# Attention on head pairs: float32r stacks on two row tiles, two-bank score units, separate PSUM rings

## The chip, the cores and the metric

The kernel runs on one core of one Trainium2 chip. The time is device microseconds of one execution. TensorE (PE) multiplies, VectorE (DVE), ScalarE (ACT) and GpSimd (POOL) do the rest, SyncE (SP) issues most DMAs. Each engine works through its own queue in order; they meet through semaphores.

## The reference, cut to what matters

A layer of three parts over x of 16 batches, 1024 tokens, 256 features: half a mixture of experts, attention with 16 heads of 16 features, half a mixture of experts again. The change is in the attention alone:

```python
latent = (x @ W_k + x @ W_v) @ W_down_kv
k = latent @ W_up_k;  v = latent @ W_up_v;  q = x @ W_q        # 16 heads of 16
scores = einsum("bhqd,bhkd->bhqk", q, k) / sqrt(256)
scores = scores * exp(-0.01 * abs(t[:, None] - t[None, :]))
out = softmax(scores) @ v;  x = x + out @ W_o
```

## The kernel before, in words

`program` runs three stages on the same five queues: `m1` (expert layer), `att` (the class `Attention`), `m2` (expert layer). Only `Attention` and its constants change.

**The plan.** `order()` yields items such as ("S", n, t, u); every engine walks this one list and does its share of each item, so the list is the order of every queue. `prep_order`, `gather_order` and `norm_order` are lists too, mixed in a slot at a time: each `None` in them ends a slot.

**The decay** is a product of two exponentials where query and key are on known sides. So each head has q and k in two versions (side 0 and 1), and a 128x128 block on the diagonal is taken from one version and put right by a product with `Dm`.

**Preparation of a batch.** `gather` (eight indirect DMAs on GpSimd, L1267) and `add` (L1169) build the residual sum; statistics, `center`, `turn` (transposes), `latent`, eight `project` items in float32, `scale` and `part` (GpSimd and ScalarE in turn) split each projection in three bf16 parts, `send` (L925) writes them to memory, `stack` (L936 to L939) reads them back as 96 rows for one head: six products of parts laid one below another. Ten heads have a place.

**S units** (L1025, TensorE): scores of one query tile of 128 against 512 keys, in one bank. VectorE takes the maximum (L1209, L1211) and keeps the diagonal block with its decay in `Sd` (L1213). After a head, `max`, `mturn` and `msplit` turn minus the maximum into three bf16 rows, `msend` (L948, L951) puts them at rows 96 to 98 of `qst` by way of memory, and GpSimd subtracts the maximum from `Sd` (L1283). The scores run some eight heads ahead (`LEAD`).

**T units** (L1060): the same scores turned, keys on the partitions, 512 queries, with the maximum already subtracted by those rows; a diagonal block is a transpose of `Sd` (L1064). ScalarE takes the exponential (L1130).

**W** (L1075): four T units of four heads, times V, on four column tiles of bank 7; a column of ones gives the sum. `norm`, `oturn`, `out` finish a batch.

S units and all small products share banks 0 to 3 in turn, whether VectorE or ScalarE empties them; T units have banks 4 to 6.

## Time and profile before

| | us |
|---|---|
| three runs: median (lowest to highest) | 6583.63 (6565.72 to 6609.01) |
| profiled execution | 6604.06 |
| its span | 6602.2 |
| PE, DVE, ACT, POOL busy | 5661.6, 5016.7, 3520.2, 2646.4 |

The profiled execution lies 0.3% above the median. In the page's forty slices of 165 us the attention fills slices 8 to 33, PE at nine tenths or more and DVE at eight. A matmul's duration holds its end in the array, so durations of successive ones overlap; the distance of starts is what one costs.

### The profile page before, as it was taken

Reading aid. Unit: us, or ns where it says so; the run is one execution under the profiler, and the core shown is the slowest. Engines: PE = TensorE matmul, PEld = TensorE weight load, DVE = VectorE, ACT = ScalarE, POOL = GpSimd, SP = SyncE. Lnnn points to the kernel's source line nnn. Section 1 sums busy time; section 2 is a strip of 40 time slices with the busy share of each in tenths; the row PEclk is TensorE's granted clock in tenths of the full one; section 3 lists DMA queues with packets and bytes.
Section 4 is the critical chain, followed back from the end, with each engine's and each line's share of the span. In section 5 each row is a group of like instructions: output and inputs, shape, how many; then the busy total and the mean of one; then the engine's idle time right before and its main releaser. Section 6 shows DMA issues by size and latency. Waiting matters only on the chain.

```text
span 6602.2 us, 121797 instructions
## 1 busy us (share of the span) xinstructions
PE 5661.6 (86%) x35980; PEld 3322.4 (50%) x35980; DVE 5016.7 (76%) x16032; ACT 3520.2 (53%) x7120; POOL 2646.4 (40%) x3844
## 2 busy tenths in 40 slices
PE   5579994599999999999999999999999975499992
PEld 5468883244444444444444444443444445488871
DVE  7645554588888888888988888889888957555674
ACT  1134442266666666676766766766666641144430
POOL 6710002454354354453543543544534227500166
PEclk9999997699999999999999999999999975599996
DMA  5433332433333333333433433433333225333486
GB/s 175 162 98 104 105 104 84 107 94 99 87 111 95 98 102 91 109 96 93 112 97 86 119 94 95 114 93 101 96 89 92 77 80 180 130 105 104 139 264 215
DMA packets 575477, 742.26 MB, mean 112 GB/s; under 512 B 106482, under 2 KB 492660, under 8 KB 574836
## 3 DMA queue, kind: packets, MB, share of 16 engines
q1 hardware_dynamic: 525684, 600.18, 31.3%
q0 software_dynamic: 49152, 134.28, 6.4%
q8 instruction: 310, 5.08, 0.3%
q14 instruction: 331, 2.71, 0.1%
HBM read 440.77 MB, written 293.34 MB: 111 GB/s over the span
## 4 chain that ended last, share of the span: by engine, by line
PE 57%; DVE 26%; POOL 9%; issue 5%; DMA 1%; SPq 1%; ACT 1%; DVEq 0%; POOLq 0%; ACTq 0%
PE psum L347 11%; PE psum L1075 10%; PE psum L1025 8%; PE psum L1060 8%; POOL xs L618 7%; DVE at_mx L1209 7%; PE psum L364 5%; DVE at_mx L1211 5%; PE psum L1064 2%; DVE at_Sd L1213 2%; PE psum L1008 2%; DVE at_XR L1169 2%; PE psum L336 2%; PE psum L355 2%; PE psum L1048 1%
## 5 line engine op out<-in xcount | busy, mean ns | idle before, releaser
L1130 ACT ACTIVATE at_P<-psum 128x512 f32<-128x512 f32 x4096 | 2227.1, 601 | 994.1 <-PE psum L1060 560.2
L1025 PE MATMUL psum<-at_kst,at_qst 96*128 96x128 bf16 (+3 forms) x7424 | 1623.3, 293 | 228.7 <-DVE at_mx L1209 115.6
L1209 DVE TENSOR_REDUCE at_mx<-psum 128x1 f32<-128x512 f32 x2048 | 1397.0, 682 | 331.5 <-PE psum L1025 326.8
L1060 PE MATMUL psum<-at_qst,at_kst 99*128 99x384 bf16 (+3 forms) x5120 | 1497.6, 326 | 4.1 <-ACT at_P L1130 3.1
L1211 DVE TENSOR_REDUCE at_mx<-psum 128x1 f32<-128x384 f32 x2048 | 1114.2, 544 | 196.2 <-PE psum L1025 196.0
L1283 POOL TENSOR_TENSOR at_Sd<-at_Sd,at_m 128x128 f32<-128x128 f32 x2048 | 755.1, 405 | 1259.1 <-DVE at_m L1219 1240.7
L1075 PE MATMUL psum<-at_P,at_V 128*17 128x512 f32 x8192 | 1146.8, 621 | 0.0
L1060 PEld LDWEIGHTS psum<-at_qst,at_kst 99*128 99x128 bf16 x5120 | 461.3, 98 | 1219.0 <-issue 995.2
L1025 PEld LDWEIGHTS psum<-at_kst,at_qst 96*128 96x128 bf16 x7424 | 704.7, 100 | 674.3 <-DVE at_mx L1213 180.9
L1267 POOL DMA_INDIRECT at_xT<-ys,at_yib x256 | 243.8, 953 | 848.4 <-DMA at_gab<-table 723.7
L1213 DVE CUSTOM_DVE_ANT_0 at_Sd<-psum,at_Dm 128x128 f32<-128x128 f32 x2048 | 566.8, 277 | 0.0
L1064 PE MATMUL psum<-at_ident,at_Sd 128*128 128x128 f32 x2048 | 562.9, 275 | 0.0
L630 POOL DMA_INDIRECT m2Y<-ys,m2yi x256 | 246.7, 964 | 612.1 <-DMA ys<-m2X 503.3
L347 PE MATMUL psum<-m2wgu,m2xgT 128*128 x1632 | 429.3, 398 | 4.3 <-issue 3.5
L1277 POOL TENSOR_TENSOR at_qf<-at_qf,at_pt 128x512 f32<-128x512 f32 x256 | 295.8, 1163 | 320.5 <-ACT at_pt L1115 320.0
L347 PE MATMUL psum<-m1wgu,m1xgT 128*128 x1584 | 416.3, 398 | 0.3 <-issue 0.3
L1277 POOL TENSOR_TENSOR at_pt<-at_qf,at_pt 128x512 bf16<-128x512 f32 x256 | 295.8, 1164 | 168.7 <-ACT at_pt L1115 167.6
L1273 POOL TENSOR_TENSOR at_qf<-at_qf,at_decn 128x512 f32<-128x512 f32 x128 | 163.4, 1277 | 456.3 <-ACT at_qf L1106 456.3
L1115 ACT ACTIVATE at_pt<-at_qf 128x512 bf16<-128x512 f32 x512 | 321.6, 629 | 37.7 <-DMA parts<-at_pt 26.4
L347 PEld LDWEIGHTS psum<-m2wgu,m2xgT 128*128 128x128 f32 x1632 | 291.0, 190 | 58.1 <-issue 8.7
L618 POOL DMA_INDIRECT xs<-m2X,m2idx x256 | 248.2, 969 | 176.1 <-DVE m2idx L445 98.8
L1064 PEld LDWEIGHTS psum<-at_ident,at_Sd 128*128 128x128 f32 x2048 | 288.7, 141 | 59.8 <-issue 5.0
(247 smaller groups left out, 8208.0 us busy)
## 6 DMA issues: line engine op xcount, KB each, us to landing
parts<-at_pt SPq DMA_DIRECT2D x768, 128.0 KB
at_qst<-parts SPq DMA_DIRECT2D x1536, 64.0 KB
at_kst<-parts SPq DMA_DIRECT2D x256, 192.0 KB
m2X<-xs SPq DMA_DIRECT2D x272, 128.0 KB, 2.1
ys<-m2X SPq DMA_DIRECT2D x272, 128.0 KB, 1.7
m1X<-xs SPq DMA_DIRECT2D x264, 128.0 KB, 2.1
ys<-m1X SPq DMA_DIRECT2D x264, 128.0 KB, 1.7
at_kst<-parts SPq DMA_DIRECT2D x256, 128.0 KB
```

Of the source, the lines that this page charges most:

```text
L347: ins = e.matmul(gu, self.xgT[:, j % 3, p, 128 * (k // 3):128 * (k // 3) + 128], self.wgu[q][:, k // 3, bass.ds(expert[j] * 512, 512)], st ...
L618: e.indirect_dma_start(self.xs, bass.IndirectOffsetOnAxis(ap=self.idx[:, xb, t, k:k + 1], axis=0), self.X[:, xb, t, :], None).then_inc(sel ...
L1025: ins = e.matmul(to[:, col - 512 * u:col - 512 * u + ln], self.qst[0:96, s, side, 128 * t:128 * t + 128], self.kst[0:96, s, 1 - side, key: ...
L1060: ins = e.matmul(to[:, col:col + ln], self.kst[0:99, s, side, 128 * kb:128 * kb + 128], self.qst[0:99, s, 1 - side, q0:q0 + ln], start=Tru ...
L1064: ins = e.transpose(to[:, 128 * (kb % 4):128 * (kb % 4) + 128], self.Sd[:, self.slot[n, kb], :], self.ident[:])
L1075: e.matmul(V[32 * hh:32 * hh + 17, :], self.V[:, b % 2, kb, (4 * g + hh) % H, :], self.P[:, i % NP, :], start=(kk == 0), stop=(kk == 7)).t ...
L1130: e.activation(self.P[:, i % NP, :], bank[4 + i % 3], ACT.Exp).then_inc(self.t_exp.sem, 1)
L1209: e.tensor_reduce(mx[:, 0:1], of, op=ALU.max, axis=AX.X).then_inc(self.by_dve.sem, 1)
L1211: e.tensor_reduce(mx[:, 1:2], of[:, 0:384], op=ALU.max, axis=AX.X)
L1213: e.tensor_tensor_reduce(out=self.Sd[:, self.slot[n, t], :], in0=of[:, 384:512], in1=self.Dm[:], scale=1.0, scalar=-3.0e38, op0=ALU.mult, ...
L1277: e.tensor_tensor(qf[:, v] if p == 0 else pt[:, v, 2, :], qf[:, v], pt[:, v, p, :], ALU.subtract).then_inc(self.part_lo.sem, 1)
L1283: e.tensor_tensor(sd, sd, self.m[:, n % 4, t:t + 1].to_broadcast([128, 128]), ALU.subtract).then_inc(self.shifted.sem, 1)
```

## The change

- Two heads make a pair. Their stacks are float32r, q and k as a high and a low part: three products of parts, 48 rows instead of 96. The first head has rows 0 to 47, the second rows 64 to 111; the maximum has two rows (high and low) behind, opposite rows of ones. Three pairs have a place.
- A score unit is 1024 columns in two banks: for o from 0 to 6 the columns of two query tiles, for o = 7 the eight diagonal blocks. VectorE alone empties it, with one maximum over eight blocks of 128, or one product with `Dm`; then `fold` takes the maxima of the diagonal blocks. It owns banks 0 to 3 as two units.
- A `step` is one score unit of one head and two T units of the other half's head, the pieces of both issued in turn. The scores run 22 steps ahead.
- All other units, T among them, go round banks 4 to 6 and are emptied by ScalarE.
- Maxima go by pair: one transpose, two small copies on ScalarE, one subtraction on GpSimd, one write, four reads. GpSimd subtracts from `Sd` once a head, over 1024 elements.
- A projection is copied once; GpSimd scales both versions in one operation, ScalarE makes the high part (`hi`), GpSimd the low part (`lo`), and two DMAs send them. `hi` waits for `parts_out` of the projection before.
- W takes two heads by two halves of the queries, still four column tiles.
- The result is copied by ScalarE and added on GpSimd (`sum`).

```diff
-        self.qst, self.kst = sb("qst", [99, NS, 2, S], BF16), sb("kst", [99, NS, 2, S], BF16)
-        self.P, self.Sd = sb("P", [128, NP, 512]), sb("Sd", [128, NSD, 128])
+        self.qst, self.kst = sb("qst", [128, NS, 2, S], F32R), sb("kst", [128, NS, 2, S], F32R)
+        self.P, self.Sd = sb("P", [128, NP, 512]), sb("Sd", [128, 4, 8, 128])
...
+        self.qr, self.qs = sb("qr", [128, 512]), sb("qs", [128, 2, 512])
+        self.hl = sb("hl", [128, 2, 2, 512], F32R)
...
+        for s in range(-16 - LEAD, 16 * NPAIR + 4):
+            p, kb, half = s // 16, s % 16 // 2, s % 2
+            while after and after[0][0] <= s:
+                yield after.pop(0)[1]
+            if half and 0 < s - 1 <= 16 * NPAIR:
+                wp, wk = divmod((s - 1) // 2 - 1, 8)
+                yield ("W", wp, wk)
+                if wk == 7:
+                    late.append((wp, self.norm_order(wp)))
+            if s % 16 == 1 and 2 <= p + 2 < NPAIR:
+                while ahead and ahead[0][0] <= (p + 2) // 8:
+                    yield from advance(ahead)
+                yield ("stack", p + 2)
+            if late and (s % 2 == 0 or not ahead or s < 128 * (ahead[0][0] - 1)):
+                yield from advance(late)
+            elif ahead and s >= 128 * (ahead[0][0] - 1):
+                yield from advance(ahead)
+            z = s + 16 + LEAD
+            score = (2 * (z // 16) + z % 2, self.ORDER[z % 16 // 2]) if z < 16 * NPAIR else None
+            turn = (p, kb, 1 - half) if 0 <= s < 16 * NPAIR else None
+            if score or turn:
+                yield ("step", score, turn)
+            if folding:
+                yield ("fold", folding - 1)
+            folding = score[0] + 1 if score and score[1] == self.DIAG else 0
+            if score and z % 16 == 15:
+                yield ("max", z // 16)
+                yield ("sub", score[0])
+                after += [(s + 3, ("mturn", z // 16)), (s + 3, ("mlo", z // 16)), (s + 3, ("sub", score[0] - 1)), (s + 3, ("msend", z // 16))]
...
+            yield from (("project", b, i), None, ("scale", b, i), None, None, ("hi", b, i), None, ("lo", b, i), None, ("send", b, i))
...
+        yield from (None, ("norm", p), None, ("share", p))
...
+    def score_pieces(self, o):
+
+        if o == self.DIAG:
+            return [(128 * t, t, 128 * t, 128, 0) for t in range(8)]
+        runs = [(0, o, 128 * o + 128, 896 - 128 * o, 1), (896 - 128 * o, o + 1, 0, 128 * o + 128, 0)]
...
+                    dst = self.parts[b % 2, of, c, 8 * hf:8 * hf + 8].rearrange("h d v t -> (h d) v t")[:, :, 512 * ch:512 * ch + 512]
+                    e.dma_start(dst, self.hl[:, :, c, :].bitcast(F32)).then_inc(self.parts_out.sem, 16)
...
+                b, s = p // 8, p % NS
+                w.wait_ge(*self.ones_set.at(1))
+                w.wait_ge(*self.parts_out.at(32 * 8 * (b + 1)))
+                w.wait_ge(*self.ended(p - NS))
+                for hh in range(2):
+                    h = 2 * (p % 8) + hh
+                    for tile, of, part in ((self.kst, 1, (0, 1, 0)), (self.qst, 0, (0, 0, 1))):
+                        for r, c in enumerate(part):
+                            row = 64 * hh + 16 * r
+                            e.dma_start(tile[row:row + 16, s].bitcast(F32), self.parts[b % 2, of, c, h]).then_inc(self.stacked[s].sem, 16)
...
+                w.wait_ge(*self.m_parts.at(p + 1))
+                e.dma_start(self.mdram[z], self.mp[:, z].bitcast(F32)).then_inc(self.m_out.sem, 16)
+                w.wait_ge(*self.m_out.at(16 * (p + 1)))
+                for hh in (1, 0):
+                    for v in range(2):
+                        e.dma_start(self.qst[64 * hh + 48:64 * hh + 50, s, v, :].bitcast(F32).rearrange("c (t q) -> c t q", q=128),
+                                    self.mdram[z, 8 * hh:8 * hh + 8].rearrange("t c q -> c t q")).then_inc(self.m_rows[s].sem, 16)
...
+        def scores(n, o, z):
+            s, r = n // 2 % NS, 64 * (n % 2)
+            w.wait_ge(*self.stacked[s].at(192 * (n // 2 // NS + 1)))
+            w.wait_ge(*self.s_read.at(z - 1))
+            ins = None
+            for col, t, key, ln, side in self.score_pieces(o):
+                if ins:
+                    yield
+                ins = e.matmul(ps[:, 1024 * (z % 2) + col:1024 * (z % 2) + col + ln], self.qst[r:r + 48, s, side, 128 * t:128 * t + 128],
+                               self.kst[r:r + 48, s, 1 - side, key:key + ln], start=True, stop=True)
+            ins.then_inc(self.s_filled.sem, 1)
...
+        def turned(p, kb, hh):
+            s, r = p % NS, 64 * hh
+            w.wait_ge(*self.m_rows[s].at(64 * (p // NS + 1)))
...
+                a = self.unit["T", p, kb, hh, qh]
+                w.wait_ge(*self.taken.at(a - 2))
+                runs = self.turned_pieces(kb, qh)
+                for q0, ln, side in runs:
+                    ins = e.matmul(bank[4 + a % 3][:, q0 - 512 * qh:q0 - 512 * qh + ln], self.kst[r:r + 50, s, side, 128 * kb:128 * kb + 128],
+                                   self.qst[r:r + 50, s, 1 - side, q0:q0 + ln], start=True, stop=True)
+                    if q0 == runs[-1][0]:
+                        ins.then_inc(self.filled.sem, 1)
+                    yield
...
+            if kind == "step":
+                score, turn = at
+                if turn:
+                    p, kb, hh = turn
+                    a = self.unit["T", p, kb, hh, kb // 4]
+                    w.wait_ge(*self.shifted.at(2 * p + 2 - hh))
+                    w.wait_ge(*self.taken.at(a - 2))
+                    e.transpose(bank[4 + a % 3][:, 128 * (kb % 4):128 * (kb % 4) + 128], self.Sd[:, (2 * p + hh) % 4, kb, :], self.ident[:])
+                work = ([scores(*score, z)] if score else []) + ([turned(*turn)] if turn else [])
+                z += 1 if score else 0
+                while work:
+                    work = [g for g in work if next(g, 1) != 1]
...
+            if kind == "hi":
+                j = 8 * at[0] + at[1]
+                w.wait_ge(*self.scaled.at(j + 1))
+                w.wait_ge(*self.parts_out.at(32 * j))
+                e.activation(self.hl[:, :, 0, :], self.qs[:], ACT.Copy).then_inc(self.q_hi.sem, 1)
...
+            if kind == "mturn":
+                p = at[0]
+                w.wait_ge(*self.m_out.at(16 * (p - 1)))
+                e.activation(self.mp[:, p % 2, 0, :], of[0:16, 0:128], ACT.Copy, scale=-1.0)
+                e.activation(self.mT[:, p % 2, :], of[0:16, 0:128], ACT.Copy, scale=-1.0).then_inc(self.taken.sem, 1)
...
+            if kind == "step" and at[1]:
+                for qh in range(2):
+                    i, a = self.p_slot(*at[1], qh), self.unit["T", *at[1], qh]
+                    w.wait_ge(*self.filled.at(a + 1))
+                    w.wait_ge(*self.weighed.at(i - NP + 1))
+                    e.activation(self.P[:, i % NP, :], bank[4 + a % 3], ACT.Exp).then_inc(self.taken.sem, 1)
...
+            if kind == "step" and at[0]:
+                n, o = at[0]
+                p, hh = n // 2, n % 2
+                of = ps[:, 1024 * (z % 2):1024 * (z % 2) + 1024].rearrange("p (b k) -> p b k", k=128)
+                w.wait_ge(*self.s_filled.at(z + 1))
...
+                    e.tensor_tensor(self.Sd[:, n % 4], of, self.Dm[:].rearrange("p (o k) -> p o k", o=1).to_broadcast([128, 8, 128]),
+                                    ALU.mult).then_inc(self.s_read.sem, 1)
...
-                    e.tensor_tensor_reduce(out=self.Sd[:, self.slot[n, t], :], in0=of[:, 384:512], in1=self.Dm[:], scale=1.0, scalar=-3.0e38,
-                                           op0=ALU.mult, op1=ALU.max, accum_out=mx[:, 2:3]).then_inc(self.by_dve.sem, 1)
+                    w.wait_ge(*self.m_max.at(p - 1))
+                    e.tensor_reduce(self.mx[:, p % 2, hh, 8 * o:8 * o + 8], of, op=ALU.max, axis=AX.X).then_inc(self.s_read.sem, 1)
...
+            if kind == "fold":
+                n = at[0]
+                w.wait_ge(*self.s_read.at(16 * (n // 2) + 2 * self.ORDER.index(self.DIAG) + n % 2 + 1))
+                last_fold = own.end(e.tensor_reduce(self.mab[:, 1, 8 * (n % 2):8 * (n % 2) + 8], self.Sd[:, n % 4], op=ALU.max, axis=AX.X))
...
-                b, i, p, v = at
-                w.wait_ge(*self.part_hi.at(4 * (8 * b + i) + 2 * p + v + 1))
-                e.tensor_tensor(qf[:, v] if p == 0 else pt[:, v, 2, :], qf[:, v], pt[:, v, p, :], ALU.subtract).then_inc(self.part_lo.sem, 1)
...
+            if kind == "lo":
+                j = 8 * at[0] + at[1]
+                w.wait_ge(*self.q_hi.at(j + 1))
+                e.tensor_tensor(hl[:, :, 1, :], qs[:], hl[:, :, 0, :].bitcast(F32), ALU.subtract).then_inc(self.q_lo.sem, 1)
...
+                sd = self.Sd[:, n % 4]
+                e.tensor_tensor(sd, sd, self.m[:, p % 2, 8 * hh:8 * hh + 8].rearrange("p (t o) -> p t o", o=1).to_broadcast([128, 8, 128]),
+                                ALU.subtract).then_inc(self.shifted.sem, 1)
```

## Rows read from the trace of the kernel before

**Rows 1.** Windows: us; busy us (instructions) of each engine; clock, DMA share, GB/s.

```profile
2000.00:3000.00 1000.00, 934.68 (x6053) 427.62 (x6052) 855.93 (x2579) 667.81 (x1263) 456.72 (x732) 0.95 0.35 99
```

**Rows 2.** Line L1060: min/median/max ns of its matmuls, first and last start.

```profile
L1060 PE MATMUL psum<-at_qst,at_kst x5120: 217/327/634, 1296.3 to 5357.8; 99*128 99x512 bf16 x79, 99*128 99x128 bf16 x40, 99*128 99x384 bf16 x39, 99*128 99x256 bf16 x39
```

**Rows 3.** Waits, 1500 to 5300 us: total us, times, longest.

```profile
ACT at_P L1130 <- PE psum L1060: 530.2, 520, 3.8
DVE at_mx L1209 <- PE psum L1025: 214.5, 272, 2.0
```

**Rows 4.** Chain of waits, TensorE leading: start us, us, what.

```profile
2507.03 0.27 PE psum L1060 x2
2507.41 0.22 PE psum L1025
2507.63 0.17 PE psum L1060 x2
2507.80 0.12 PE psum L1064
...
2509.13 0.98 PE psum L1075 x8
```

**Rows 5.** Chain of waits, VectorE leading.

```profile
2532.12 1.58 DVE at_XR L1169 x4
...
2534.38 0.60 DVE at_mx L1209
2534.98 0.47 DVE at_mx L1211
2535.45 0.20 DVE at_Sd L1213
```

**Rows 6.** Groups by line and shape, 1500 to 5300 us: busy us, mean ns.

```profile
L1283 POOL TENSOR_TENSOR at_Sd<-at_Sd,at_m 128x128 f32<-128x128 f32 x1896 | 699.0, 405 | 1158.0 <-DVE at_m L1219 1139.7 <-PE psum L1025 18.1
...
L1277 POOL TENSOR_TENSOR at_pt<-at_qf,at_pt 128x512 bf16<-128x512 f32 x224 | 259.2, 1165 | 160.0 <-ACT at_pt L1115 158.8
...
L1008 PE MATMUL psum<-at_xT,at_wq 128*128 128x512 f32 x224 | 110.6, 617 | 0.0
...
L1018 PE MATMUL psum<-at_wuv,at_lat 64*128 64x256 f32 x224 | 80.8, 492 | 3.9 <-DVE at_mx L1213 3.9
```

**Rows 7.** Timeline, expert stage and attention: start us, us, engine, count.

```profile
800.52 0.96 PE L364 MATMUL psum<-m1wdn,m1hT 128*128 x6
801.31 1.56 PE L347 MATMUL psum<-m1wgu,m1xgT 128*128 x6
...
801.31 0.40 PE L347 MATMUL psum<-m1wgu,m1xgT 128*128 x1
...
5342.73 2.06 ACT L1130 ACTIVATE at_P<-psum 128x512 f32<-128x512 f32 x4 [0.53 <-PE psum L1064]
```

**Rows 8.** Timeline, the first batch's projections: sends on SP, then ACT.

```profile
1123.79 71.28 SPq L925 DMA_DIRECT2D parts<-at_pt  x48
1199.42 2.64 SPq L936 DMA_DIRECT2D at_qst<-parts  x6
...
1163.73 0.60 ACT L1105 ACTIVATE at_qf<-psum 128x512 f32<-128x512 f32 x1 [1.65 <-POOL at_pt L1277]
...
1166.71 0.63 ACT L1115 ACTIVATE at_pt<-at_qf 128x512 bf16<-128x512 f32 x1 [1.89 <-DMA parts<-at_pt]
1168.91 1.15 ACT L1115 ACTIVATE at_pt<-at_qf 128x512 bf16<-128x512 f32 x2 [1.58 <-DMA parts<-at_pt]
```

**Rows 9.** Timeline: a gather on POOL, the maxima and a stack on SP.

```profile
1206.52 0.95 POOL L1267 DMA_INDIRECT at_xT<-ys,at_yib  x1 [0.30 <-issue]
...
2503.72 0.27 SPq L948 DMA_DIRECT2D mdram<-at_mp  x1
...
2505.17 0.57 SPq L951 DMA_DIRECT2D at_qst<-mdram  x2
...
2505.79 2.63 SPq L936 DMA_DIRECT2D at_qst<-parts  x6
```

569 lines of the change are left out of this document (213 added, 356 removed).

## Prediction, made before the changed kernel had run

> **What bounds the kernel now.** I read the windows of the profile first: in a steady millisecond of the attention stage VectorE is busy 856 us and ScalarE 668 us, and TensorE's 935 us is a modelled figure [rows 1]. The stage runs from the first to the last turned-score matmul (a T unit), 1296 to 5358 us: 4062 us for 4096 T units, so 1.98 us for two of them [rows 2]. The two expert stages around it are not touched. The waits point both ways: ScalarE waits 530 us for T units, VectorE 214 us for score (S) units [rows 3]. The chain of waits has both kinds of stretch. Where TensorE leads, a 512-column step is 0.22 us, a T unit with 384 columns 0.17, a float32 transpose 0.12, four W products together 0.98, and the first T unit after them 0.27, that is 0.10 more [rows 4]. Where VectorE leads, one query tile costs 0.60 + 0.47 + 0.20 = 1.27 us [rows 5]. TensorE needs for four S and four T units 4 x 0.22 + 4 x 0.17 + 2 x 0.12 + 0.98 + 0.10 = 2.9 us; 1024 such groups are 2970 us, and the preparation of 16 batches (below) adds some 500. VectorE needs 256 x 8 x 1.27 = 2600 us plus maxima, splitting and preparation, and is busy 86%. So neither is the bound alone: 4062 is about 1.16 times TensorE's 3500.
>
> **The change, in the new unit: a step** (one 1024-column score unit of one head and two T units of another; 2048 steps, 16 for each of 128 pairs).
>
> TensorE. Float32r streams like bf16: six 512-column products end after 1.56 us, the last taking 0.40, so 0.23 each; but six with 256 columns take 0.96, so 0.13 each less an end of about 0.3, and transposes come every 0.12: below about 256 columns the float32 weight load sets the pace [rows 4, 7]. I price pieces of 128, 256, 384 and 512 columns at 0.12, 0.13, 0.17 and 0.23. `score_pieces` gives 2 or 3 pieces, but 8 of 128 columns for the diagonal unit; `turned_pieces` gives 2 or 3 for the two T units. Scores and turned scores now sit on different row halves and are issued alternately. Whether two row tiles overlap no row shows; the nearest is W, four float32 products on four column tiles: 0.98 us for all, where a single 512-column float32 product lasts 0.99 us (110.6 us for 112 products of two instructions each) [rows 4, 6]. I take full overlap. Going through the seven alignments of o and kb (the score unit is 22 steps ahead, so kb 0 meets the diagonal), with the later of two pieces setting each round, the row part is 0.49 to 0.59 us, mean 0.53, and 1.13 in a diagonal step; without overlap 0.94 and 1.4. A double step then costs 2 x 0.53 + 2 x 0.12 (transposes) + 0.98 (W) + 4 x 0.10 for entering the row tiles twice and leaving full-array or column mode = 2.7 us; a diagonal one 3.9. Bounds for the four changes of mode: nothing, and 0.17 each (a matmul's end: 0.40 against a step of 0.23 [rows 7]).
>
> At this place the Trainium skill speaks against the change. *TensorEngine Tiling (Array Packing)*, Key Properties, says that changing the tiling mode drains TensorE, while tiles of one mode work independently. The trace agrees with the first as far as it shows it (0.10 us behind W, [rows 4]) and is silent on row tiles; with a drain as long as that matmul end the sum would be 4 x 0.07 x 1024 = 290 us higher.
>
> VectorE. From 0.60 (512) and 0.47 (384) a 1024-column maximum costs 0.60 + 4 x 0.14 = 1.16 us [rows 5]. A head needs seven, one product with the decay and one fold over it, 1.18 and 1.13 by the same slope: 10.4 us, against 10.2 before. What goes is the splitting of the maxima into three bf16 parts, the copy of the residual sum, half the small maxima. So VectorE's floor is 21.9 us a pair plus 14.5 us a batch (four sums of 1.58 us, statistics, centring): 3035 us. A diagonal double step is 2 x 1.18 + 2 x 1.13 = 4.6 us, above TensorE's 3.9.
>
> ScalarE. Four exponentials in a row take 2.06 us, about 0.5 each behind the first [rows 7]: 16 us a pair, some 20 with its copies. It is not the bound and stays off the sum. PSUM: VectorE owns four banks as two units, ScalarE's units share three; each side still has one unit in hand, so I charge nothing there (the rival "coupling" prices it).
>
> **The sum for the T phase.**
> 1. Pairs: 7 x 2.7 + 4.6 + 0.7 (transposes of the weighed sums and of the maxima) = 24.1 us; x 128 = 3085.
> 2. Preparation that steps carry: float32 projections 0.99 us, values 0.72 [rows 6]; with transposes and the output product about 30 us of TensorE a batch, of which 5 go to item 4. 26 x 16 = 416, VectorE's 14.5 lying half beside it.
> 3. The maxima. `max` falls after the score unit of step 16p-7, `mturn` at 16p-4, and T needs the rows at 16p: four steps, 6.4 us or so. The way is transpose 0.3, two small ScalarE copies behind an exponential 1.0, GpSimd 0.4, SyncE's write 0.27 and landing (next issue 1.45 us after it), four reads of 0.28 and about 2 to land [rows 9]: 6.5 us. It fits narrowly. Where GpSimd is taken it doesn't: a gather is eight issues of 1.25 us [rows 9], ahead of `sub` and `mlo` once a batch; a 1024-element GpSimd operation is 0.40 for 128 and 1.17 for 512 [rows 6], so 2.2 us, and in the projections `sub`, `scale`, `lo` queue up, and behind the waiting `hi` on ScalarE stand the exponentials. Before, the scores led by eight heads and nobody waited. Together 10 us a batch (nothing if cover holds, 18 if each case costs in full): 160.
> 4. The burst. Expanding `order()` item by item: batch b's items start at step 128(b-1), get one slot a step and lose even steps to `late`. At step 128(b-1)+97 comes `stack` of the next batch's first pair, whose loop yields all that is left: nineteen slots, from `scale` of projection 5 to the values, with no step between, for b = 2 to 15 (four slots for b = 1). That is a serial chain: `hi` waits until the previous send has landed, there is one buffer. The same chain in the first batch of before: 48 sends in 71.28 us, 8.9 us a projection, with ScalarE at 1166.71 and 1168.91 released by the DMA, the second 5.2 us after 1163.73, when GpSimd's last part had let it go on [rows 8]. New: landing 6 (1 MB for 0.75), `hi` 1.1, `lo` 2.2, 0.2 = 9.5 us; from `lo` of projection 4: 9.5 + 9.5 + 6 + 1.1, then four value copies 2 = 28 us. TensorE waits in the values for ScalarE, ScalarE's exponentials stand behind `hi`, VectorE gets no scores: all three stop, but for the first 3 us. 25 x 14 = 350. Nothing covers it.
> Sum 3085 + 416 + 160 + 350 = 4011 us against 4062: -51.
>
> **Before the phase** ten heads were stacked (from 1199.42 us) and 40 query tiles taken; T began at 1296. Now one stack of twelve DMAs at 0.42 [rows 9] and 22 units of 1.16: about 1245, so -50. In all -101 on the profiled run's 6604; this run lies 0.3% above the median of the runs shown, 6584, so 6483.
>
> **Rivals.**
> - *VectorE's pace.* If changes of mode and loads cost TensorE little, VectorE sets 3035; with 100 for the maxima and 350 for the bursts 3485: -577 - 50 = 5950 to 6000; halfway cases to 6300. For it: VectorE is busy 86% now. Against: 0.13 for 256 float32r columns.
> - *Coupling.* The three engines' needs are nearly equal, in fixed order with one spare unit. If the 1.16 of before holds on items 1 and 2 (3500), +560: 7040. Against: the small operations that held VectorE up (0.9 us of splitting a head) are gone.
> - *No overlap of the row tiles*, the one that ends on the other side by itself: the row part 0.94 instead of 0.53 is 0.82 a double step, 7 x 0.82 x 128 = 735 us: 7220. It decides where less than some six sevenths of the two rows' work overlaps (101 of 735). For it: no row shows such tiles; every weight load is now float32. Against: W's column tiles overlap fully.
> - *The burst hidden*, were buffers to cover it: -350, 6140. Against: T and scores come only after the loop.
>
> **How the numbers follow.** My case (overlap, bursts, narrow maxima) 0.42, its own range 6250 to 6720; VectorE's pace 0.22; coupling 0.18; no overlap 0.14; burst hidden 0.04. Predicted 6483, 1.5% faster. The range 5950 to 7150 takes in the first three and leaves out most of no overlap and a little below. About 1% is what a measurement can tell from no change. Faster by over 1%: 0.42 x 0.55 + 0.22 + 0.04 = 0.49; within 1%: 0.42 x 0.3 = 0.13; slower 0.38.
>
> **What would show it.** Fourteen gaps of 25 us on TensorE, VectorE and ScalarE, 128 steps apart, with ScalarE waiting at `hi` for the DMA. Step length outside them: 1.45 to 1.6 us right, 1.35 VectorE's pace, over 1.8 no overlap. Starts of a score piece and its turned partner some ns apart show the overlap, a row part of 0.5 us its price. T's start at about 1245 us. I am wrong if the gaps are absent, or if the step exceeds 1.8 us.

## The result, and the profile after

| | before | after |
|---|---|---|
| median (lowest to highest) | 6588.99 (6565.72 to 6614.6) | 7107.82 (7080.1 to 7148.7) |
| span of the profiled execution | 6602.2 | 7052.8 |
| T phase | 4062 | 4583 |
| time at 1.2 GHz in it | 324 | 970 |

The changed kernel is slower by 519 us: 1.079 times the time before, 95% interval 1.0762 to 1.0818. The forecast was 6483. The T phase (from the first to the last turned-score matmul) begins 70 us earlier and lasts 521 us longer, and the expert stages did not move. The two profiled executions differ by 451 us only: that of the changed kernel (7055 us, not among the ten of the median) is the shortest of twelve executions, and also the one with the least time at 1.2 GHz. This is the line of its matmuls, answering to [rows 2] (min/median/max ns, first and last start):

```profile
L945 PE MATMUL psum<-at_qst,at_kst x5120: 214/392/794, 1226.7 to 5809.4; 50*128 50x512 f32 x80, 50*128 50x256 f32 x40, 50*128 50x384 f32 x39, 50*128 50x128 f32 x38
```

The window that answers to [rows 1] (busy us of PE, PEld, DVE, ACT, POOL; clock, DMA share, GB/s), the waits that answer to [rows 3], from 1500 to 5800 us (4300 us instead of 3800), and the page's slices of the granted clock:

```profile
2000.00:3000.00 1000.00, 866.21 (x5224) 420.01 (x5224) 656.21 (x757) 580.41 (x1093) 314.87 (x206) 0.86 0.48 95
```

```profile
ACT at_P L1117 <- PE psum L945: 1091.6, 1294, 3.4
PEld psum L1033 <- ACT at_P L1117: 797.4, 941, 2.8
DVE at_mx L1193 <- PE psum L933: 782.5, 896, 4.2
DVE at_Sd L1189 <- PE psum L933: 541.1, 155, 25.9
```

```profile
PEclk9999995898888888888899998999989995589996
```

Every engine has more idle time than before: PE 866 us of a millisecond instead of 935, VectorE 656 instead of 856, ScalarE 580 instead of 668. No engine has become the bound by its work. ScalarE's wait for T units doubled, and TensorE now waits about 800 us for ScalarE before its transposes. Before, the largest sum of such waits at its T units was this, in 3800 us:

```profile
PEld psum L1060 <- ACT at_P L1130: 56.8, 112, 0.8
```

The granted clock, 0.95 in this window before, is 0.86.

**Where the time goes.** Three stretches show it. First a pair with nothing beside it, in the last batch (timeline: start, us; the bracket is the idle time before and what ended it):

```profile
5639.65 0.50 PE L933 MATMUL psum<-at_kst,at_qst 48*128 48x512 f32 x1
5639.65 0.18 PEld L945 LDWEIGHTS psum<-at_qst,at_kst 50*128 50x128 f32 x1
5639.65 0.50 PE L945 MATMUL psum<-at_qst,at_kst 50*128 50x512 f32 x1
...
5641.29 0.33 PE L1033 MATMUL psum<-at_ident,at_Sd 128*128 128x128 f32 x1
...
5642.74 0.33 PE L1033 MATMUL psum<-at_ident,at_Sd 128*128 128x128 f32 x1 [0.46 <-ACT at_P L1117]
```

The score piece and its turned partner start together, so the two row tiles do overlap. Such a pair takes 27.8 us at full clock. Without its waits TensorE's starts add up to 24.1 us, as forecast; the rest is waits: the transpose opens a T unit in a ring of three banks and stands 0.46 us for ScalarE, four times a pair, and a stretch around the diagonal that VectorE leads. Second, the burst (ScalarE's `hi`, then SyncE's sends):

```profile
2619.53 1.06 ACT L1088 ACTIVATE at_hl<-at_qs 128x1024 fp32r<-128x1024 f32 x1 [1.64 <-DMA parts<-at_hl]
...
2627.55 1.06 ACT L1088 ACTIVATE at_hl<-at_qs 128x1024 fp32r<-128x1024 f32 x1 [6.47 <-DMA parts<-at_hl]
...
2635.55 1.06 ACT L1088 ACTIVATE at_hl<-at_qs 128x1024 fp32r<-128x1024 f32 x1 [6.46 <-DMA parts<-at_hl]
```

```profile
2615.01 25.23 SPq L883 DMA_DIRECT2D parts<-at_hl  x8
```

```profile
2590.00:2615.00 25.00, 22.09 (x129) 9.04 (x121) 16.21 (x18) 15.92 (x31) 13.53 (x7) 0.93 0.41 107
2615.00:2641.00 26.00, 11.98 (x49) 7.14 (x49) 1.61 (x2) 9.11 (x15) 14.07 (x6) 0.66 0.35 132
2641.00:2667.00 26.00, 22.89 (x148) 10.69 (x147) 19.52 (x21) 14.77 (x30) 4.20 (x3) 0.88 0.56 92
2667.00:2693.00 26.00, 23.43 (x175) 11.41 (x167) 20.83 (x23) 17.07 (x34) 4.45 (x4) 1.00 0.46 63
```

A chain of 8.0 us a projection, and in its 26 us VectorE works 1.6. There are fourteen such gaps of 24.7 to 26.6 us (from the start of one exponential to the end of the next), 128 steps apart, and a short one in the first batch. The windows also show the third place: the clock falls in the gap (0.66) and is not back when the work is (0.88 in the 26 us after it). Of the 970 us at 1.2 GHz, 271 lie in the gaps, where TensorE mostly stands and the clock costs next to nothing; 128 lie in the rest of the pairs with a gap, and 554 in the other pairs that carry preparation.

**What the clock costs.** The kernel e10 below has the same kind of pair, without a slot of preparation, at either level. The second and third window show it; the first is the pair just before the second:

```profile
3516.00:3542.00 26.00, 24.68 (x182) 12.34 (x181) 22.16 (x23) 18.15 (x36) 4.20 (x3) 1.00 0.49 64
3543.00:3579.00 36.00, 34.81 (x180) 15.77 (x179) 22.27 (x24) 18.66 (x37) 9.92 (x9) 0.66 0.39 64
4100.00:4126.00 26.00, 24.66 (x182) 12.12 (x181) 21.94 (x24) 18.15 (x36) 6.97 (x6) 1.00 0.50 72
```

The same 180 matmuls take 36.4 us with 25 us of them at 1.2 GHz, and 26.2 us without: 0.41 us lost for each microsecond at the lower level (it would be 0.5 if TensorE alone set the pace). Executions of one and the same program say nearly the same. The mean granted clock of a whole execution gives its time at 1.2 GHz. The changed kernel's twelve spans go from 7053 to 7147 us, with 1650 to 1901 us at 1.2 GHz. Over 93 executions of the nineteen changed programs, each compared with others of its own program, a microsecond more at 1.2 GHz goes with 0.37 us more time (correlation 0.98); over 45 of the kernel before it is 0.48. These are correlations: no difference of the program can stand behind them, but a disturbance that lengthens waits and so lowers the clock could.

Outside the gaps the changed kernel has 699 us at 1.2 GHz in the T phase, 375 more than before. At 0.41 to 0.5 these are 154 to 188 us of the 521; the fifteen gaps, 361 us less fifteen steps, are 337; what is left is between 4 us faster and 30 us slower than before. So the gain of the float32r pairs that the forecast counted on is absent, and the gaps and the clock are the loss.

The first window is a warning. In it TensorE is busy 24.68 of 26 us at full clock. The next pair begins as busy, and 12 us into it the clock fell. What made it fall there, no run shows.

### The profile page after: what moved, and what is told of

It is laid out like the page before. It is cut to its first block, busy times and chain, and to the rows that moved or that the text cites. A ratio compares the mean times of both kernels' runs of the same rounds, so it can differ in the third digit from the quotient of the medians.

```text
span 7052.8 us, 109796 instructions
## 1 busy us (share of the span) xinstructions
PE 5807.1 (82%) x35596; PEld 3511.1 (50%) x35596; DVE 4584.4 (65%) x8862; ACT 3498.7 (50%) x7061; POOL 2203.9 (31%) x1732
## 4 chain that ended last, share of the span: by engine, by line
PE 55%; DVE 13%; POOL 11%; issue 7%; DMA 6%; ACT 6%; SPq 2%; ACTq 0%; POOLq 0%; DVEq 0%
PE psum L933 11%; PE psum L1049 11%; PE psum L346 10%; POOL xs L617 7%; PE psum L1033 5%; PE psum L363 5%; DVE at_mx L1193 5%; DMA parts<-at_hl 4%; ACT at_P L1117 4%; PE psum L945 4%; POOL at_hl L1250 2%; DVE at_mab L1198 2%; PE psum L1023 2%; DMA at_qst<-parts 2%; PE psum L989 2%
## 5 line engine op out<-in xcount | busy, mean ns | idle before, releaser
L1193 DVE TENSOR_REDUCE at_mx<-psum 128x8 f32<-128x1024 f32 x1792 | 2159.5, 1220 | 935.7 <-PE psum L933 931.3
L933 PE MATMUL psum<-at_kst,at_qst 48*128 48x128 f32 (+3 forms) x7168 | 1770.5, 365 | 149.5 <-DVE at_mx L1193 109.0
L945 PE MATMUL psum<-at_qst,at_kst 50*128 50x512 f32 (+3 forms) x5120 | 1537.6, 397 | 3.5 <-ACT at_P L1117 3.3
L933 PEld LDWEIGHTS psum<-at_kst,at_qst 48*128 48x128 f32 x7168 | 1116.2, 202 | 520.4 <-DVE at_mx L1193 180.7
L1256 POOL TENSOR_TENSOR at_Sd<-at_Sd,at_m 128x1024 f32<-128x1024 f32 x256 | 484.6, 1893 | 2077.7 <-DVE at_m L1208 2077.4
L945 PEld LDWEIGHTS psum<-at_qst,at_kst 50*128 50x128 f32 x5120 | 829.7, 199 | 14.7 <-ACT at_P L1117 9.6
L1189 DVE TENSOR_TENSOR at_Sd<-psum,at_Dm 128x1024 f32<-128x1024 f32 x256 | 312.9, 1223 | 577.7 <-PE psum L933 573.1
L1250 POOL TENSOR_TENSOR at_hl<-at_qs,at_hl 128x1024 fp32r<-128x1024 f32 x128 | 301.2, 2354 | 358.8 <-ACT at_hl L1088 358.8
L1245 POOL TENSOR_TENSOR at_qs<-at_qr,at_decay 128x1024 f32<-128x1024 f32 x128 | 302.7, 2365 | 353.3 <-ACT at_qr L1083 348.2
L1198 DVE TENSOR_REDUCE at_mab<-at_Sd 128x8 f32<-128x1024 f32 x256 | 309.5, 1209 | 0.0
```

The source lines that it names most:

```text
L933: ins = e.matmul(ps[:, 1024 * (z % 2) + col:1024 * (z % 2) + col + ln], self.qst[r:r + 48, s, side, 128 * t:128 * t + 128], self.kst[r:r + ...
L945: ins = e.matmul(bank[4 + a % 3][:, q0 - 512 * qh:q0 - 512 * qh + ln], self.kst[r:r + 50, s, side, 128 * kb:128 * kb + 128], self.qst[r:r ...
L1193: e.tensor_reduce(self.mx[:, p % 2, hh, 8 * o:8 * o + 8], of, op=ALU.max, axis=AX.X).then_inc(self.s_read.sem, 1)
L1198: last_fold = own.end(e.tensor_reduce(self.mab[:, 1, 8 * (n % 2):8 * (n % 2) + 8], self.Sd[:, n % 4], op=ALU.max, axis=AX.X))
L1250: e.tensor_tensor(hl[:, :, 1, :], qs[:], hl[:, :, 0, :].bitcast(F32), ALU.subtract).then_inc(self.q_lo.sem, 1)
L1256: e.tensor_tensor(sd, sd, self.m[:, p % 2, 8 * hh:8 * hh + 8].rearrange("p (t o) -> p t o", o=1).to_broadcast([128, 8, 128]), ALU.subtract ...
```

## The experiments

The columns T phase to rest are from the profiled execution. The ratio is to the kernel before (same chip, 95% interval). "Gaps" are those above 8 us, each counted less a step of 1.6; "slow in gaps" is the time at 1.2 GHz that lies in them. "Rest" is the T phase less the gaps less half the time at 1.2 GHz outside them. "Whole" is the time at 1.2 GHz in the whole execution, the median over the executions of a kernel. It matters where the profiled one is not typical: for the changed kernel it has 1644 us instead of 1813, for e7 1723 instead of 1623, for e18 915 instead of 1047. The expectations count a stretch at 1.2 GHz only where it begins in the T phase; their 935, 1365, 737 and 1174 are 970, 1423, 745 and 1182 here. The experiments follow in the order in which they ran.

| | ratio | T phase | at 1.2 GHz | slow in gaps | gaps | rest | whole |
|---|---|---|---|---|---|---|---|
| before | 1 | 4062 | 324 | 0 | 0 | 3899 | 1042 |
| after | 1.079 [1.0762, 1.0818] | 4583 | 970 | 271 | 337 | 3896 | 1813 |
| e1 transpose first | 1.0617 [1.0576, 1.0659] | 4544 | 1201 | 347 | 325 | 3792 | 1858 |
| e2 no burst | 1.091 [1.0853, 1.0968] | 4718 | 1423 | 3 | 8 | 4000 | 2092 |
| e3 one unit after the other | 1.0989 [1.0914, 1.1063] | 4751 | 1044 | 365 | 341 | 4071 | 1750 |
| e4 lead of 8 | 1.0941 [1.0891, 1.0991] | 4786 | 1437 | 281 | 321 | 3887 | 2033 |
| e5 one row tile | 1.415 [1.4095, 1.4205] | 6799 | 5013 | 365 | 342 | 4132 | 5850 |
| e6 no fold | 1.0661 [1.0626, 1.0695] | 4544 | 1023 | 299 | 336 | 3846 | 1744 |
| e7 two buffers | 1.058 [1.0546, 1.0613] | 4572 | 1059 | 190 | 256 | 3881 | 1623 |
| e8 score pieces twice | 1.1083 [1.1031, 1.1134] | 4890 | 1396 | 284 | 329 | 4005 | 1967 |
| e9 = e1 + e7 | 1.046 [1.0427, 1.0493] | 4431 | 1021 | 286 | 270 | 3793 | 1688 |
| e10 = e9 + e2 | 1.012 [1.0078, 1.0161] | 4189 | 745 | 0 | 0 | 3817 | 1417 |
| e11 subtraction split | 1.0943 [1.0904, 1.0982] | 4747 | 1392 | 357 | 333 | 3897 | 2049 |
| e12 = e1 + e6 | 1.0471 [1.0433, 1.051] | 4427 | 1084 | 359 | 336 | 3729 | 1759 |
| e13 = e10, smaller portions | 1.0423 [1.0371, 1.0475] | 4424 | 1182 | 22 | 27 | 3818 | 1751 |
| e14 = e13, gather split | 1.0425 [1.0387, 1.0463] | 4427 | 1154 | 21 | 27 | 3834 | 1795 |
| e15 = e14, no fold | 1.0211 [1.0157, 1.0265] | 4250 | 877 | 29 | 33 | 3792 | 1574 |
| e16 = e10 + 128-row filler | 1.0014 [0.9988, 1.004] | 4127 | 209 | 0 | 0 | 4022 | 897 |
| e17 = e10 + 64-row filler | 1.0404 [1.0348, 1.0461] | 4404 | 537 | 0 | 0 | 4135 | 1222 |
| e18 = e10 + filler before the waits | 1.0198 [1.0152, 1.0245] | 4199 | 264 | 0 | 0 | 4067 | 1047 |

### e1: the half without the transpose first

```diff
+    def halves(self, kb):
+        return (0, 1) if kb < 4 else (1, 0)
-            for qh in range(2):
+            for qh in self.halves(kb):
```

> Edit: of the two T units of a step, the one that holds the transposed diagonal block is filled first (for kb 4 to 7 the second half of the queries comes first, in the unit numbers, on TensorE and on ScalarE). Then the transpose needs the bank that was emptied one unit earlier. Theory A (a pair without preparation takes 27.8 us in the changed kernel, of which 24.1 are TensorE's own work, some 2.2 waits of the transpose for ScalarE's exponential in the ring of three banks, 1.4 waits for VectorE around the diagonal units): the waits for ScalarE go, 2.1 us x 128 = 270 us, 7108 becomes about 6840, and a bare pair takes 25.7. Rival B (TensorE's own work is dearer than I took it, the wait is slack that moves elsewhere): 7080 to 7110, a bare pair stays within 0.3 us of 27.8.

The bare pair goes from 27.8 to 26.2 us: the ring's wait before the transpose is real. The time falls by only 94 us (7014), half of what the pairs would give (128 x 1.6 = 205). The rest falls by 104, so the saving itself is half: of the pairs with preparation the first four get 0.7 to 1.2 us shorter, the fifth and sixth 0.8 to 0.9 longer. The time at 1.2 GHz plays a small part: in whole executions it is 45 us more by the medians (1858 and 1813), though 231 more in the two profiled ones.

### e2: a slot every step, so no burst

```diff
-            elif ahead and s >= 128 * (ahead[0][0] - 1):
+            if ahead and s >= 128 * (ahead[0][0] - 1):
```

> Edit: the preparation gets a slot in every step, besides the slot that norm, oturn and out take; so nothing is left when the next batch's stack is due, and no burst is forced. Theory A (the 14 bursts stop all engines for about 23 us each over an ordinary step): 14 x 23 = 322 us less, some 5 us a batch of TensorE's work and the ScalarE copies come back into the steps (70), and less of the time is at 1.2 GHz: 7108 becomes 6800 to 6870, no gap over 8 us between exponentials. Rival B (the preparation is bound by its own serial path of sends, so the waits spread into the steps): 7000 to 7100, ScalarE still waits for sends in hi.

The gaps are gone, 329 us, and the kernel is slower. Prepared pairs now take 31 to 47 us. Outside the gaps 1420 us run at 1.2 GHz instead of 699, and the rest is 104 us higher. With one buffer for the parts the waits of `hi` for the send fall into the steps (four in 300 us, up to 4.2 us each) instead of into one gap, and ScalarE's exponentials stand behind each. So a burst that is seen in the trace isn't the price of the burst.

### e3: the two units issued one after the other

```diff
-                while work:
-                    work = [g for g in work if next(g, 1) != 1]
+                for g in work:
+                    for _ in g:
+                        pass
```

> Edit: the pieces of the score unit are issued one after another and then those of the two T units, instead of in turn; all products, banks and waits are the same. Two products of one row tile follow each other and cannot overlap except where the tiles change. Theory A (overlap of the two row tiles is nearly full: 0.53 us a row part against 0.94): a step is 0.41 us longer where TensorE leads, 6.6 us a pair less what the waits for ScalarE and VectorE (3.7 us) absorb: 4 to 6 us x 128, so 7108 becomes 7600 to 7900. Rival B (two 512-column products side by side take 0.33 us against 0.46 one after another, so overlap is worth a third of that): 7250 to 7450.

Neither came. The row tiles overlap without the alternation (timeline, TensorE):

```profile
5820.56 0.49 PE L933 MATMUL psum<-at_kst,at_qst 48*128 48x512 f32 x1
5820.57 0.49 PE L945 MATMUL psum<-at_qst,at_kst 50*128 50x512 f32 x1
```

The T unit is issued behind all pieces of the score unit and yet starts 10 ns after its first one. Only in the diagonal step, with eight score pieces of 128 columns ahead of it, does it start 0.50 us late:

```profile
5829.30 0.77 PE L933 MATMUL psum<-at_kst,at_qst 48*128 48x128 f32 x5
5829.80 0.44 PE L945 MATMUL psum<-at_qst,at_kst 50*128 50x384 f32 x1
```

The bare pair is 29.3 us, 1.5 more, and the rest rises by 175 us, about 128 x 1.5: the 127 us of this run (7235) are real waits, not the clock. They don't price the whole overlap; e5 does.

### e4: a longer lead of the scores

```diff
-    NS, NP, LEAD, DIAG = 3, 8, 6, 7
+    NS, NP, LEAD, DIAG = 3, 8, 8, 7
```

> Edit: LEAD 6 becomes 8, so the scores run 24 steps ahead and the maxima have six steps on their way to memory and back instead of four. Theory A (the way of the maxima costs the changed kernel some 3 to 10 us a batch, where GpSimd is taken): 40 to 160 us less, 6950 to 7070. Rival B (it fits in four steps, which are 1.74 us and not 1.6, and what is lost around there is VectorE's and ScalarE's): within 25 us of 7108.

Slower (7236), and more lead gives nothing: the rest is 3887 against 3896. So no cost of the way of the maxima is to be seen. With the lead the alignment of score and T units shifts too, and a bare pair takes 28.5 us instead of 27.8. Outside the gaps 457 us more run at 1.2 GHz in the profiled execution; by the medians of whole executions it is 220 more, which at 0.37 is 81 of the 128 us.

### e5: both units of a step on one row tile

```diff
-            turn = (p, kb, 1 - half) if 0 <= s < 16 * NPAIR else None
+            turn = (p, kb, half) if 0 <= s < 16 * NPAIR else None
```

> Edit: a step takes the T units of the head of the same number in its pair as the score unit (half instead of 1 - half), so both use the same row tile, and every product must follow the other. The order of the heads in P, W and the release of the stacks is turned with it; the work is the same. Issuing the pieces one after another did not keep them apart (their starts stayed 10 ns apart), this does. Theory A (two tiles side by side are worth what I took: a row part of 0.67 us with its entry becomes 0.94 + 0.1): a bare pair goes from 27.8 by 16 x 0.37 = 5.9 us less at most 2 of absorbed waits, to 31.7 to 33.7; 500 to 750 us more, 7600 to 7850. Rival B (a round of two 512-column products takes 0.33 us and two in a row 0.46; small pieces are paced by weight loads either way): a bare pair of 29.5 to 31, 7350 to 7500.

Far beyond both. A bare pair takes 56.1 us, all of it at 1.2 GHz, and TensorE is busy throughout. The first two windows are of this kernel, the third is the expert stage of the changed kernel, float32r on 128 rows:

```profile
7850.00:7906.00 56.00, 55.62 (x182) 29.81 (x182) 22.95 (x23) 20.26 (x36) 4.19 (x3) 0.50 0.23 30
7906.00:7960.00 54.00, 53.63 (x177) 29.73 (x180) 21.75 (x23) 20.12 (x36) 4.19 (x3) 0.50 0.01 1
```

```profile
500.00:1100.00 600.00, 547.50 (x3433) 478.63 (x3431) 347.25 (x895) 248.26 (x645) 16.03 (x16) 0.96 0.34 105
```

A TensorE that is busy 99% was granted half its clock where most of its work sits on one half of the rows at a time, and 0.96 where it is busy 91% on all of them. The Trainium skill (*TensorE: Matmul & The Clock Gate*, What's actually happening) ties the clock to how busy the engine has been; by its busy time alone the first window would be the faster one, and the trace disagrees. Eight pairs of this kernel with preparation (four second and four sixth ones of a batch) ran wholly at full clock and took 36.1 to 36.5 us, against 33.2 and 33.1 in the changed kernel at the same places: at that level the overlap is worth some 3 us a pair there. The bare pair gives an estimate too: 56.1 us of a TensorE that never waits at half clock are 28 us of work at full clock, 4 more than the 24.1 with two tiles. Both are less than the 5.7 (7 x 0.82) of the rival. The remainder of the 41% comes with 3949 us more at 1.2 GHz outside the gaps.

### e6: no fold

```diff
             if kind == "fold":
+                continue
```

> Edit: fold, VectorE's maximum over a head's diagonal blocks in SBUF (1.13 us, twice a pair), is left out; those blocks don't enter the maximum, a constant stands in their place. Theory A (VectorE leads for some 8 us of each pair around the diagonal units, and TensorE waits 1.4 us there): a bare pair goes from 27.8 to about 26.4, 180 us less over 128 pairs if TensorE's clock stays as it is: 6900 to 6960. Rival B (TensorE and ScalarE's ring set the pair, VectorE's 1.4 us is found again in waits for ScalarE): a bare pair over 27.3, 7050 to 7110.

Bare pair 26.9, 0.9 less, of 2.4 us of VectorE's work; the time falls by 72 us to 7036. VectorE leads for a part of a pair only.

### e7: two buffers for the parts

```diff
-                w.wait_ge(*self.parts_out.at(32 * j))
+                w.wait_ge(*self.parts_out[j % 2].at(32 * (j // 2)))
```

> Edit: the high and low parts of a projection have two buffers, each with its semaphore, so hi waits for the send before the last one. Everything else is as in the changed kernel. Theory A (the burst is the serial chain landing 6, hi 1.1, lo 2.2 that I worked out, 24.7 us from exponential to exponential): what remains is scale 2.4, hi 1.1, lo 2.4 three times but the last lo, and the value copies: 17 us. 14 x 8 = 110 us less in the gaps, a little more in pairs with projections: 6960 to 7000. Rival B (the gap is set by GpSimd's and ScalarE's queues and not by the landing): gaps over 22 us, 7070 to 7110.

The gap shrinks from 24.7 to 19.3 us, against 17 expected, and all of them together by 81 us; time 6996, 112 less. The time at 1.2 GHz in whole executions is 190 us less by the medians. Behind the landing stand `hi`, `lo` and the copies; the scaled projection they start from still has one buffer.

### e8: score pieces twice where TensorE waits

```diff
+                for _ in range(times):
+                    ins = e.matmul(ps[:, ...], self.qst[r:r + 48, ...], self.kst[r:r + 48, ...], start=True, stop=True)
```

> Edit: in the steps 40 to 61 of each 128, where VectorE has the sums, statistics and centring to do, TensorE issues each score piece twice (the second writes the same values in the same place). It only adds work. Theory A (the stage loses to TensorE's clock: 935 us of the T phase are at 1.2 GHz against 324 in the kernel before, 558 of them outside the bursts, and most of these follow the stalls of steps 43 to 47; a bare pair takes 36.5 us with 25 of them at 1.2 GHz and 26.2 without in the run with the transpose first): the clock holds, the pair of steps 48 to 63 goes from 41 to 37 or less, 30 to 100 us less, 7010 to 7080. Rival B (the clock is a bystander there, VectorE leads anyway and the added products cost where it doesn't): 7110 to 7250.

`times` is 2 in the steps 40 to 61 of each 128. More work of 48 rows doesn't hold the clock: 1396 us at 1.2 GHz, 426 more than without it in the profiled executions (154 more by the medians of whole ones), and the ratio rises from 1.079 to 1.1083. The pair of steps 48 to 63 takes 57.6 us instead of 41.2. The rest is 109 us higher, so the added products themselves cost time too.

### e9: e1 and e7 together

> Edit: the T unit with the transpose first, and two buffers for the parts of a projection, together. Theory A (both losses are separate and TensorE's clock stays as in the single runs; the single runs gave ratios 1.0617 and 1.058 to the kernel before where the changed kernel has 1.079): 1.041 of the kernel before, about 6880. Rival B (what the waits lose less, TensorE loses more at 1.2 GHz, since it has idle time either way): 1.05 to 1.06, 6930 to 7000, with over 1100 us of the T phase at 1.2 GHz.

6892 and 1.046: the two gains nearly add up (1.7% and 2.1% of before; 3.3% together).

### e10: e9 and a slot every step

> Edit: as the run with both, and a preparation slot in every step, so no burst. With one buffer this alone cost 80 us, with 1365 us at 1.2 GHz. Theory A (the serial chain with one buffer made the prepared pairs of that run long, 41 to 45 us): with two buffers they fall to about 36, so 6800 to 6880. Rival B (the prepared pairs are long because TensorE, idle a little in every step, goes to 1.2 GHz): no better than the run with both, 6900 to 7050, and over 1200 us at 1.2 GHz again.

6656, below both expectations. The edit of e2, which cost 1.2% alone, gains 3.4% here: without gaps, and with `hi` no longer held by the last send, batches take 264 us instead of 281. The 270 us of gaps go, the rest is 24 us higher, and the time at 1.2 GHz outside gaps stays as it was (745 and 735). So here the stall didn't come back in the steps as time at 1.2 GHz, as it did in e2. Which of the two other edits is behind that, the second buffer or the transpose first, isn't shown: no run has one of them alone with a slot every step.

### e11: GpSimd's subtraction in eight operations

```diff
+                for t in range(8):
+                    ins = e.tensor_tensor(sd[:, t], sd[:, t], self.m[:, p % 2, 8 * hh + t:8 * hh + t + 1].to_broadcast([128, 128]), ALU.subtract)
```

> Edit: GpSimd subtracts the maximum from Sd in eight operations of 128 elements, as the kernel before did, instead of one of 1024; the rest is the changed kernel. Theory A (VectorE's operations on two SBUF operands, L1219 and L1146, are held until the GpSimd operation beside them has ended: 1.92 and 1.98 us instead of 0.29 and 0.47, the end equal to GpSimd's end): their longest falls to 0.7 us or less where sub is beside them, the 56 us they lose in all go; the time 0 to 80 us less, 7030 to 7110. Rival B (they wait for something else): the 1.9 us stay. GpSimd's own time grows from 1.9 to 2.9 us a head, which may cost up to 30 us.

It was made for this stretch of the changed kernel (timeline):

```profile
3663.96 1.90 POOL L1256 TENSOR_TENSOR at_Sd<-at_Sd,at_m 128x1024 f32<-128x1024 f32 x1 [22.50 <-DVE at_m L1208]
3664.08 2.12 DVE L1219 TENSOR_TENSOR at_OT<-at_On,at_rc 128x128 f32<-128x128 f32 x2
...
3667.07 1.89 POOL L1256 TENSOR_TENSOR at_Sd<-at_Sd,at_m 128x1024 f32<-128x1024 f32 x1
3667.26 3.17 DVE L1146 SCALAR_TENSOR_TENSOR at_XR<-at_xT,at_gab,at_XR 128x256 f32<-128x256 f32 x4
```

VectorE's operation on two SBUF operands ends only after GpSimd's: beside one of 1.89 us a sum takes up to 1.99 us, beside two in a row 2524 ns. Split, the longest sum on VectorE falls from 2524 to 678 ns (the median stays 475 to 480), so the cause is right. But nothing is gained: the rest stays (3897 and 3896), GpSimd needs 2.9 us a head instead of 1.9, and the kernel is 109 us slower (7217). With it go 422 us more at 1.2 GHz in the profiled executions, 236 by the medians of whole ones; why the split brings them, no run tells. The Trainium skill (*SBUF — State Buffer*, SBUF: two separate sides) says that the pair of ports these two share is held for a whole instruction; the trace agrees, with 1926 ns for an L1219 whose median is 290.

### e12: e1 and e6 together

> Edit: the T unit with the transpose first, and VectorE's fold left out (the diagonal blocks don't enter the maximum). It closes the account of a bare pair: 27.8 us in the changed kernel, 26.2 with the transpose first, 26.9 without fold. Theory A (24.1 us are TensorE's own work and the waits for ScalarE and VectorE are the rest): 24.6 to 25.3 at 2.4 GHz; if the clock holds 1.045 of the kernel before, about 6900. Rival B (the two overlap, the later of both rules): 26 us, 6990.

Bare pair 25.2: the two savings add up (27.8 - 1.6 - 0.9 = 25.3). The 1.1 us above TensorE's own 24.1 no run assigns.

### e13: VectorE's preparation in smaller portions

```diff
             yield ("stats", b, t)
-            if t % 2:
-                yield None
+            yield None
...
-            if t % 4 == 3:
+            if t % 2 == 1:
```

The sums go by twos in the same way, and one empty slot behind the centring goes.

> The kernel of e10 (transpose first, two buffers, a slot every step), with VectorE's preparation of a batch in smaller portions: the sums in twos instead of fours, one statistic a slot instead of two, two centrings a slot instead of four. The work is the same, ten slots more. Theory (a double step has one score unit in hand, so a portion above about 0.8 us on VectorE stops TensorE and ScalarE, and TensorE then falls to 1.2 GHz): the pair with the statistics, 46 us in e10, goes to 36 to 38 and the one before it loses 1 to 2; a batch 264 to about 255; time to 6655 - 14 x 10 = 6515 to 6570, ratio 0.99 to 0.998, the first kernel here to pass below before. Rival (the work is what costs, not its portions, since VectorE is the bound in these steps): pair 3 stays above 43, its neighbours take over what it loses, time 6630 to 6680.

Wrong by 300 us. The pair with the statistics stays at 45.6 us (47.5 in e10), so portions aren't its price, and the time rises by 211 us over e10. The rests are equal, 3818 and 3817; the profiled executions differ by 437 us at 1.2 GHz and 27 us of gaps (334 us at 1.2 GHz by the medians of whole executions, at 0.37 to 0.5 some 120 to 170 us). Windows of e10, then of e13:

```profile
4000.00:5000.00 1000.00, 945.16 (x5969) 468.44 (x5968) 761.87 (x886) 652.24 (x1239) 341.92 (x227) 0.91 0.54 106
```

```profile
4000.00:5000.00 1000.00, 935.39 (x5345) 459.70 (x5341) 717.84 (x811) 588.36 (x1109) 308.82 (x206) 0.82 0.50 96
```

One tenth fewer matmuls at nearly the same busy time: they take longer. This run led to the last three.

### e14: the gather in four portions

```diff
-            yield ("gather", b, half)
-            yield from [None] * 10
+            for c in range(4):
+                yield from (("gather", b, half, c), None)
+            yield from [None] * 6
```

> e13 with each gather of eight indirect DMAs on GpSimd cut in four portions of two, one a slot, so that the subtraction from Sd and the low part of the maxima stand behind 2.5 us of issues instead of 10. Theory (the maxima's chain is a wait there, item 3 of the prediction): the first pair of a batch, 35.0 us in e10, goes to 30 to 32, the second 33.9 to 32: a batch -4 to -6, time 60 to 80 us below e13. Rival (nothing waits for GpSimd in those steps, the pair is long because VectorE carries four sums): e14 within 15 us of e13.

Equal to e13: the gather in front of the maxima holds nobody up. With e4, no run shows anything of item 3 of the sum.

### e15: the same without the fold

> e14 without the fold (the maxima of the diagonal blocks are left out, two operations of 1.2 us a pair on VectorE). Beside transpose-first alone the same cut was worth 113 us (7014 to 6901) in pairs that TensorE leads. Theory (the prepared pairs are set by VectorE): worth the full 2.4 us in them, 14 x 5 x 2.4 + 128 x 0.3 x 1.0 = about 200 us. Rival (prepared pairs are set by TensorE with its clock): about 1 us a pair, 110 to 130 us.

147 us, between the two theories: 277 us less at 1.2 GHz, and the rest falls by 42.

### e16: a matmul of zeros on all rows in each of 90 steps of a batch

```diff
                     w.wait_ge(*self.taken.at(a - 2))
+                    u = 16 * p + 2 * kb + 1 - hh
+                    if 3 <= u and u % 128 < 90 and p < 120:
+                        e.matmul(bank[4 + a % 3], self.fz[0:128, 0:128], self.fz[0:128, 128:640], start=True, stop=True)
                     e.transpose(
```

> The kernel of e10 with one matmul more in each of the first 90 steps of a batch (those beside the preparation): 128 rows of zeros against 512 columns, bf16, into the turned unit's bank before its transpose writes it; the result is unchanged. At full clock it costs TensorE some 0.22 us plus a change of mode 0.1, up to 0.3 us x 90 x 15 = 400 us if TensorE leads. Theory (in the prepared steps TensorE falls to 1.2 GHz because its full array stands idle too much, and the runs so far order by the time at 1.2 GHz: T phase of e10 4189 with 737 us slow, of e13 4424 with 1174): time at 1.2 GHz below 350, time 6655 + 400 - 190 = 6750 to 6900. Rival (the clock follows something that a filler does not reach, the waits themselves): time at 1.2 GHz stays at 700 or more and the time goes to 7050 or more.

Work added, time saved: 6598, 58 us less than e10, and equal to before. The intervals of the two ratios don't touch. Time at 1.2 GHz falls from 745 to 209 us, the rest rises by 205 (1347 fillers, so 0.15 us each). Of the 536 us fewer, 142 lie in the last two pairs of a batch, where no filler stands; why the clock holds there too, no run tells. Its window and clock:

```profile
3000.00:4000.00 1000.00, 953.07 (x6305) 455.79 (x6298) 763.00 (x883) 662.49 (x1243) 362.41 (x237) 0.97 0.54 108
```

```profile
PEclk9999997799999999999999999999999975599996
```

### e17: the same with 64 rows

```diff
+                        e.matmul(bank[4 + a % 3], self.fz[64 * hh:64 * hh + 64, 0:128], self.fz[64 * hh:64 * hh + 64, 128:640], start=True, stop=True)
```

> As e16, but the filler has 64 rows, on the row tile of the turned unit that follows, so there is no change of mode before the score pieces but it waits for its row tile only. Theory (one row tile doesn't hold the clock, as the kernel with every unit on one tile, e5, was at 1.2 GHz with TensorE busy): time at 1.2 GHz stays at 700 or more, time above that of e16, 6950 to 7200. Rival (any work counts alike): within 40 us of e16 with the same clock.

The same instruction on half the rows: 537 us at 1.2 GHz instead of 209, and 271 us more time than e16 by the medians (6868 to 6598; 277 in the T phase). It helps the clock a little against e10, less than I expected it not to (700 or more), and costs more than it gives. Its rest is 113 us above that of e16; which part of a filler on one row tile costs that, no run here tells.

### e18: a filler in W's form, before the waits

```diff
+                    if 4 <= u and u % 128 < 90 and p < 120 and u % 16 not in (1, 2, 3):
+                        e.matmul(V[64:81, :], self.fz[:, 0:17], self.fz[:, 128:640], start=False, stop=False)
```

> As e16, but the filler is of the form of a W product: 128 rows, 17 columns of the array, 512 streamed, zeros accumulated into bank 7, and it stands before the waits of a step, so that it runs while TensorE would stand still. Theory: it costs little of the path (0 to 0.15 us a step) and gives part of the clock back: time at 1.2 GHz 400 to 600, time 6560 to 6700. Rival (no help for the clock): time at 1.2 GHz 700 or more, time 6700 to 6900.

There are 1079 fillers, not 1347, since three steps of sixteen go without. In the profiled execution 264 us run at 1.2 GHz. It is the shortest of four, 6657 against a median of 6716; by the medians of whole executions this kernel has 370 us less at 1.2 GHz than e10, and e16 520. So a filler with 17 columns but all rows holds the clock for a good part. The other half of the theory fell: the rest rises by 250 us, 0.23 a filler, so before the waits it is dearer. Work at the head of a step is on the path even where a wait follows.

## Why the prediction was wrong, by its own steps

**What held.** The two row tiles overlap; a double step of TensorE's own work is 2.84 us against 2.7 forecast, a pair 24.1 against 24.1. The bursts came at the forecast steps, 24.7 to 26.6 us long against 25, though with other parts: the sends land after 3.9 us, not 6, and a projection takes 8.0, not 9.5. T began at 1227, forecast 1245 (a stack's DMAs were priced at 0.42 us each, where its row gives 2.63 / 6 = 0.44). The maximum over 1024 columns takes 1.22 us (1.16), and a 1024-element GpSimd operation 1.9 to 2.4 (2.2).

**Item 1, the pairs: the step that failed.** The sum charged nothing for PSUM, "each side still has one unit in hand". At full clock a pair takes 27.8, not 24.1: over 128 pairs 473 us. Before, T units had three banks to themselves; now the small products share these three, and a T unit's transpose stands until ScalarE, which empties two units a step, has freed one: TensorE's wait for an exponential there went from 57 us to 797. e1 removes 1.6 us of the 3.7, e6 0.9, and together they add up (e12); 1.1 stay open. In pairs with preparation e1 gives less, so the 473 charge the bare pair's waits to all pairs. The rival "coupling" named this, at 0.18.

**Items 2 and 3, preparation and maxima.** Forecast 576 us. T phase less gaps, less half of the 699 us at 1.2 GHz outside them, less 128 x 27.8 leaves 338; with 0.41 in place of a half, 401. It was over-priced: of the way of the maxima (in whose sum the 2 us for the reads to land stand in none of its rows) no run shows a cost (e4, e14), and that the small products go into waits which the pairs have anyway is likely, but not shown. In the third pair of a batch it is dear nonetheless: 47.5, 45.6 and 47.8 us in e10, e13 and e16, with 18, 30 and 12 us of them at 1.2 GHz, so the clock isn't its price. VectorE is busy some 30 to 33 us of it. Why that pair takes 20 us more than a bare one stays open; e13 shows only that the size of VectorE's portions isn't it.

**Item 4, the bursts.** 350 forecast, 337 there. The size is right, the view behind it wrong: e2 takes them away and loses. A stall in one place and the same waits spread over the steps aren't worth the same; the removal pays only in e10, beside a second buffer and the transpose first.

**The term that is missing: TensorE's clock.** 970 us at 1.2 GHz instead of 324; the 699 outside the gaps are 287 to 350 us of the T phase. The sum took every duration from rows of a stage at 0.95 of the clock [rows 1] and asked nowhere whether the new kernel would be granted the same. It could have: the forecast itself had bursts in which TensorE stands, and a turned score product now uses 50 rows of the array where it used 99 [rows 2]. What sums to 4583: 3558 (bare pairs) + 337 + 350 + 338. Against the forecast's 4011 that is +473 for the ring, +350 for the clock, -13 for the bursts, -238 for preparation and maxima; with them the gain of 101 turns into a loss.

So the rival "coupling" gave nearly the right time (7040), but for half a wrong reason: its factor 1.16 covered waits, and 287 to 350 of the 572 us above the sum were the clock. That is luck.

One sign was misjudged as well. A step "over 1.8 no overlap", says the forecast. Outside the gaps a step took 2.07 us on average, and 1.74 in a bare pair, with the tiles overlapping all the same. The same measure gave 1.98 for the kernel before, so the mean could not tell that rival from waits.

That the clock is a cause, not only a companion of waits, is shown by e16 (more work, less time), with e17 (the same instruction on half the rows, more time) beside it; that it decides between two orders of the same work is what e10 and e13 suggest. In the changed kernel itself no run held the clock up, so its share in the loss is worked out from the 0.41 and 0.5, not measured by itself.

## What to carry to other kernels

Put the granted clock into the sum: a change that makes TensorE wait, or that moves its work to fewer rows of the array, is to be priced with the clock rows of before beside it, and every experiment is read with its time at 1.2 GHz, since a saving of 200 us can be eaten by it unseen. Where a stage spends much of its time at the lower clock, a throwaway matmul on all rows can be worth more than it costs (here 58 us net). Remove a stall together with what makes it: the new order alone lost 83 us (e2), the buffer alone gained 112 (e7), both with the transpose first gained 452 (e10). And where a time at 1.2 GHz is read from one profiled execution, compare it with the others of the same program first: for the changed kernel it was 170 us below their median.

## What the runs showed of the hardware that I had not expected

- Two row tiles run side by side without being issued alternately: starts 10 ns apart in e3, though with eight short pieces ahead 0.50 us. The first round behind a transpose, two 512-column float32r pieces, costs 0.33 us by the starts of e3 (5820.56 to 5820.89), against the 0.23 that I had priced.
- TensorE was granted 1.2 GHz while busy 99% on one row tile (e5). A filler of 128 rows brought the time at that level from 745 to 209 us, the same filler of 64 rows only to 537.
- After a gap of 26 us the clock was still at 0.88 over the next 26 us, and in e10 a pair in which TensorE was busy 34.81 of 36 us ran at 0.66, behind one at full clock in which it was busy 24.68 of 26.
- One and the same program differs between executions by up to 273 us at 1.2 GHz (e13), and over 93 executions the time goes with it at 0.37 us each.
- A VectorE operation on two SBUF operands waits for the whole of a GpSimd operation beside it: 290 ns become 1926, and 475 become 2524 beside two in a row.
